# A window-attention kernel: the fourth projection's bank and the place of the second variance

**Profiler page.** How to read it: one execution, slowest core, us unless ns; L and a number is a source line. 1 busy time by engine, 2 the same in 40 slices (tenths; PEclk the granted TensorE clock), 3 DMA queues, 4 the chain that set the end, 5 groups by cost and what they waited for, 6 DMA issues and landing times.

```text
span 1288.5 us, 38471 instructions; the slowest of 8 cores (1282.4 to 1288.5 us)
## 1 busy us (share of the span) xinstructions
PE 1104.3 (86%) x16954; PEld 535.2 (42%) x16954; DVE 997.0 (77%) x1447; ACT 788.7 (61%) x1218; POOL 266.0 (21%) x135
## 2 busy tenths in 40 slices
PE   1467999999999999999999999999999999449873
PEld 0134353535353535353535454545444445113321
DVE  5235688888888888888888888888888888686642
ACT  0143757676767676767676767676666666327664
POOL 0202132313131313131313131313131310100000
PEclk9988999999999999999999999999999999679987
DMA  4000101010001000000000000000001000469896
GB/s 91 1 3 2 37 3 35 31 35 36 35 36 35 36 34 36 35 36 34 36 34 36 34 36 34 37 34 36 35 35 35 29 9 36 100 149 204 272 271 153
DMA packets 47753, 72.06 MB, mean 56 GB/s; under 512 B 8924, under 2 KB 43364, under 8 KB 43620
## 3 DMA queue, kind: packets, MB, share of 16 engines
q1 hardware_dynamic: 43900, 52.67, 15.0%
q10 hardware_dynamic: 3688, 16.93, 3.3%
HBM read 34.84 MB, written 33.62 MB: 53 GB/s over the span
## 4 chain that ended last, share of the span: by engine, by line
PE 65%; DVE 16%; SPq 6%; issue 4%; DMA 2%; ACT 2%; ACTq 1%; POOL 1%; DVEq 0%; POOLq 0%
PE ps L619 10%; PE ps L707 9%; PE ps L694 9%; PE ps L598 6%; PE ps L585 5%; SPq L366 4%; PE ps L634 4%; DVE mx L1110 4%; PE ps L553 4%; PE ps L524 4%; PE ps L480 3%; PE ps L537 3%; DVE f L1128 3%; PE ps L559 3%; PE ps L496 3%
## 5 line engine op out<-in xcount | busy, mean ns | idle before, releaser
L405 POOL TENSOR_TENSOR rstd<-var,half_neg 128x32 f32<-128x32 f32 x32 | 202.2, 6318 | 806.9 <-DVE var L1089 806.9
L900 ACT ACTIVATE rows_in<-ps 128x512 f32<-128x512 f32 x256 | 132.2, 602 | 123.8 <-PE ps L598 123.6
L949 ACT ACTIVATE rows_in<-ps,hidden 128x512 f32<-128x512 f32 x256 | 156.0, 688 | 72.5 <-PE ps L694 72.4
L1110 DVE TENSOR_REDUCE mx<-ps 128x8 bf16<-128x512 f32 x256 | 162.7, 683 | 45.9 <-PE ps L559 45.9
L1128 DVE SCALAR_TENSOR_TENSOR f<-x,channels,f 128x1024 f32<-128x1024 f32 x128 | 163.0, 1281 | 10.2 <-ACT f L923 4.9
L1128 DVE SCALAR_TENSOR_TENSOR rows_in<-rows_in,channels 128x1024 f32<-128x1024 f32 x128 | 164.0, 1281 | 6.7 <-DVE rows_in L1128 0.5
L694 PE MATMUL ps<-z,w 64*128 64x512 f32 x512 | 135.3, 640 | 9.7 <-DVE z L1179 8.8
L839 ACT ACTIVATE rows_in<-ps,vecs,qmask 128x512 f32<-128x512 f32 x128 | 99.6, 778 | 70.8 <-PE ps L524 70.0
L619 PEld LDWEIGHTS ps<-rows_in,v 128*64 128x64 f32 x4096 | 124.6, 138 | 22.3 <-issue 22.3
L619 PE MATMUL ps<-rows_in,v 128*64 128x64 f32 x4096 | 133.5, 223 | 0.4 <-DVE z L1228 0.4
L1228 DVE STREAM_TRANSPOSE z<-ps 128x1024 f32<-128x1024 f32 x64 | 79.9, 1248 | 60.9 <-PE ps L619 60.7
(11 more groups left out here) (193 smaller groups left out, 1522.1 us busy)
## 6 DMA issues: line engine op xcount, KB each, us to landing
rows_out<-in_x SPq DMA_DIRECT2D x16, 1024.0 KB, 5.5
out<-rows_out SPq DMA_DIRECT2D x56, 192.0 KB
rows_in<-y_scratch SPq DMA_DIRECT2D x10, 1024.0 KB, 9.6
y_scratch<-f ACTq DMA_DIRECT2D x8, 1024.0 KB, 4.3
y_scratch<-rows_in ACTq DMA_DIRECT2D x7, 1024.0 KB, 4.5
rows_in<-y_scratch SPq DMA_DIRECT2D x3, 896.0 KB, 15.6
rows_in<-y_scratch SPq DMA_DIRECT2D x3, 768.0 KB, 17.0
max_rows<-mx_t SPq DMA_DIRECT2D x128, 4.0 KB, 1.7
```

The costliest lines, as they stand in the source:

```text
L405: return tt(rstd[:], var[:], half_neg[:], ALU.pow).then_inc(S[signal], 1)
L900: actf(prob[:, o % 2, b, :], ps[:, s_bank + b, :], ACT.Exp).then_inc(S["exp_done"], 1)
L949: actf(hid[:, k % 2, j, :], ps[:, f_banks[j], :], ACT.Gelu, bias=b_1[:, j // 2:j // 2 + 1]).then_inc(S["gelu_done"], 1)
L1110: V.tensor_reduce(mx[:].rearrange("p (a c) -> p a c", c=32)[:, 2 * (j % 2):2 * (j % 2) + 2, c0:c0 + 4], ps[:, guard_bank(k, j // 2) + j % ...
```

**Starting point.**

| what | before |
|---|---|
| median of the runs | 1290.44 us |
| profiled execution, its own time | 1290.28 us |
| its span on the slowest core (8 cores: 1282.4 to 1288.5) | 1288.5 us |
| PE (TensorE matmul) busy | 1104.3 us, 86% |
| DVE (VectorE) busy | 997.0 us, 77% |
| ACT (ScalarE) busy | 788.7 us, 61% |
| POOL (GpSimd) busy | 266.0 us, 21% |
| mean granted TensorE clock, by core | 0.949 to 0.961 |
| chain that ended last | PE 65%, DVE 16%, issue 4% |

**Computes.**

```python
xn = _layernorm(x_hw, norm1_g, norm1_b)              # first norm, over 64 channels
qkv = windows_8x8(xn) @ qkv_w + qkv_b                # 4 heads of 16
attn = softmax(q @ k.T * scale + bias)
out = (attn @ v) @ proj_w + proj_b                   # the attention projection
x_hw = x_hw + out                                    # the residual
xn = _layernorm(x_hw, norm2_g, norm2_b)              # second norm
ffn = gelu(xn @ ffn_w1 + ffn_b1) @ ffn_w2 + ffn_w2_b
x_hw = x_hw + ffn + depthwise_conv3x3(x_hw)
# layer 1: tanh filter taps from the image's mean, 3x3 filter, low and high parts
```

**Patch.** Each of the four projections gets its bank from a list; the fourth goes to bank 5 (`g_bank + 1`) instead of bank 0. It waits for the tile's last exponential instead of the third residual, and the first guard's second half, which writes the same bank, waits for the fourth residual. On VectorE the variance of the second norm is computed ahead of the maxima of guard (1, 0) instead of behind them.

```diff
+        proj_banks = (proj_bank, proj_bank, proj_bank, g_bank + 1)
...
                 for s in range(2):
+                    if n == 0 and g and s:
+                        pe.wait_ge(S["x1_ready"], 4 * g)
                     if n and (k, hp) != (2, 0):
                         pe.wait_ge(S["guard_max"], 16 * g + n + s - (3 if k >= 2 else 1))
...
                     pe.wait_ge(S["o_ready"], OCTS * T + o + 1)
-                    if o:
+                    if o == OCTS - 1:
+                        pe.wait_ge(S["exp_done"], 16 * T + 16)
+                    elif o:
                         pe.wait_ge(S["x1_ready"], 4 * T + o)
...
-                    mm(ps[:, proj_bank, :], w_p, o_sb[:, o % 2, :], start=True, stop=True).then_inc(S["proj_mm"], 1)
+                    mm(ps[:, proj_banks[o], :], w_p, o_sb[:, o % 2, :], start=True, stop=True).then_inc(S["proj_mm"], 1)
...
                 V.tensor_tensor(by_window(x1_of(T)[:, 2:10, 1:257]),
-                                ps[:, proj_bank, :].rearrange("p (w r c) -> p w r c", w=8, r=WS),
+                                ps[:, proj_banks[q], :].rearrange("p (w r c) -> p w r c", w=8, r=WS),
...
                 next_max(0, 2, 3)
+                variance(second_norm(T), proj_bank)
                 next_max(1, 0, 1)
-                variance(second_norm(T), proj_bank)
                 late_taps(CUT + 4, HALF_TAPS)
                 next_max(1, 2, 3)
                 next_max(2, 0, 1)
```

**Outcome.** The kernel needs nearly the same time, 0.25% more.

The changed kernel takes 1293.76 us against 1290.55 us in the same session, medians of 12 runs each; the ratio is 1.0025, 95% interval 1.0015 to 1.0034. It is slower by 3.2 us, a third of the 9.5 us that were forecast. In some executions, whatever the kernel, the cores of a die run at a lower granted clock and take some 4 to 10% longer; all ratios here are of the other executions alone.

A forecast was written before the change was run, and what follows sets the result against it. VectorE, TensorE and GpSimd were taken to bound the kernel in turn between two attention rounds. A loss of 0.7 - 0.05 = 0.65 us in each of 14 to 15 tiles, about 9.5 us, gave 1299.5 us, range 1294 to 1304.

The forecast's parts named there:

- the 9.5 us that were forecast: Whole kernel: 0.65 us lost in each of 14 to 15 tiles, about 9.5 us; slower had chance 0.83.
- the forecast had 1.2: Guard (1, 1): its second half waits for the later maxima of guard (1, 0), so TensorE runs 1.2 us late.
- The forecast had 0.7: Splitting of rstd: it waits for the later maxima of guard 2 and begins near 600.3 instead of 599.64, 0.7 us later.
- About 0.05 us a tile are gained: Fourth projection's new bank: a tap holds VectorE until 584.43, so the fourth residual starts only some 0.05 us earlier.
- 0.7 - 0.05 = 0.65 us: Each of 14 to 15 tiles: 0.7 us lost by the later splitting, less 0.05 us gained by the bank.
- The splitting, which waited for GpSimd, now waits for these maxima: Splitting of rstd: guard 2's maxima, ending at 600.3, hold it, though GpSimd would be done at 599.4.
- The way to the other side: Guard 2's maxima still end before GpSimd; each tile keeps 0.2 and 0.05 us, giving 1287 us; faster had chance 0.07.

**Why the prediction was right in its direction and wrong in its size.**

- **The main cause of the outcome was named.** The kernel became 3.2 us slower (1.0025) mainly because VectorE now does the variance of the second norm ahead of two maxima that TensorE needs. The guards are cheap score products of the next tile; VectorE takes maxima of each, and guard (1, 1) can write its two banks only as the maxima of guard (1, 0) are taken. The variance, put ahead of these maxima, waits for statistics that TensorE computes only behind guard (1, 0). VectorE idles 1.85 us, in the second half of it with two maxima ready to be taken, and guard (1, 1) comes late: with the variance moved alone its last products start 1.09 us later than before, where the forecast had 1.2. With the variance moved alone the kernel was slower by 0.66% (0.45 to 0.88), and the splitting of rstd, the step that all of the feed-forward waits for, came 0.56 us later in each middle tile. The forecast had 0.7, so this term was a quarter too large. It had rounded 0.66 up, and had let the splitting begin where the maxima are recorded to end; it begins 0.08 us ahead of that (600.49 against 598.09 + 2.48 = 600.57). With the variance put between the two maxima in the changed kernel, variance and GpSimd start when they did in the change, the second maximum ends 0.60 us earlier, and so does the splitting begin. So the late maximum carries the loss, not the variance's own time.

- **"About 0.05 us a tile are gained" by the bank was the step that failed.** The bank lets the fourth projection start without waiting for the third residual (the addition of a quarter of the attention's output to the input). With the bank changed alone the splitting came 0.22 us earlier in each middle tile. The forecast compared the recorded end of the projection (584.48) with the recorded end of the tap that holds VectorE (584.43). But in the kernel before the fourth residual began 0.04 us after the projection's end (584.52), and in the changed kernel it begins at 584.85, 0.09 us ahead of the recorded end of the tap (583.67 + 1.27 = 584.94). The two compared ends thus stood 0.13 us too close, and the gain is 0.05 + 0.04 + 0.09 = 0.18 us; by the first maxima it is 0.22 us. The Trainium skill, in "Perfetto Trace Analysis", section "Per-instruction lifecycle: what the profiler-reported window actually captures", has VectorE's recorded end at the point where the memory has acknowledged the last bytes. A next instruction that starts 0.09 us ahead of such an end agrees with that.

- **The sum.** 0.7 - 0.05 = 0.65 us was forecast for a tile. Measured are 0.56 - 0.22 = 0.34 at the splitting, and 0.32 from tile to tile (65.13 against 64.81). From the first tile's mark (the fourth turning of the attention output on VectorE) to the last tile's the usual core needs 972.8 us instead of 967.7, that is 5.1 us more. The forecast's "about 9.5 us" is this term, nearly twice too large: over 14 tiles the bank's 0.17 us make 2.4 us of the difference, and the variance's 0.14 us make 2.0.

- **Nothing was forecast for the last tile, and it gave back 1.3 us.** From the last tile's mark to its splitting, 24.4 us became 23.1 on nearly every core. In the windows from 2 to 12 us behind the mark the granted clock of TensorE was 0.66 before and 0.83 after. With the variance moved alone, and the old bank, six cores had 0.82 or 0.83 and needed 23.1 to 23.3 us, and the two with 0.66 and 0.64 needed 24.2 and 24.3. So this goes with the clock and not with the bank; what moved the clock there was not tried. The two parts make 5.1 - 1.3 = 3.8 us. The medians have 3.2, and the two profiled spans 2.8 (1291.3 and 1288.5): what lies ahead of the first mark and behind the last splitting differs between the cores of one execution by up to 5 us (before) and 7 us (after), more than what is left.

- **"The splitting, which waited for GpSimd, now waits for these maxima" was right.** The wait of 0.45 us for GpSimd is gone. GpSimd was even faster than assumed, at 5.44 us instead of 6.41. A convolution tap, which VectorE had run as the power started, no longer stands there. With that tap moved behind two maxima in the kernel before, the power took 5.44 us as well, the splitting came 0.53 us earlier, and the kernel gained 0.54% (0.38 to 0.70). So GpSimd did end the wait before the change, by the tap's doing.

- **The way to the other side,** in which the maxima of guard 2 still end before GpSimd and the kernel takes 1287 us, did not come. After the change the splitting starts at 600.49 in the tile shown, and GpSimd is done at 598.76.

- **Not settled:** why TensorE falls to half its clock in more tiles in some kernels, in the feed-forward, which makes each of these tiles about 1 us longer. The changed kernel has one such tile on most cores, as before, so the 0.32 us a tile do not hang on it. With the bank alone it decided the outcome: 0.22 us less in a tile, 5 such tiles on most cores, ratio 0.9999. The wait of TensorE just ahead of the spread of rstd over the channels does not set their number by its length: it is 1.2 to 1.4 us before and with the bank alone (1 and 5 such tiles), and 0.6 to 0.8 us in the change and with the variance between the maxima (1 and 4). What sets it was not tried.

**What to carry to other kernels.**

Before an operation is moved ahead on an engine that works in order, find when its input is ready. If that is later than the work it jumps over, the engine idles, and everybody who waits for that work pays: here 0.2 us of an earlier start were bought with 1.1 us of TensorE. Splitting the work around it (one maximum ahead, one behind) took back 0.60 us in each tile, though not all: the maxima of guard 2 still start 17.43 us from the mark, where with the variance behind both they start after 16.94, and the splitting is only 0.04 us earlier than there (19.83 against 19.87). The larger gain, 0.54%, came from moving the tap away from the start of GpSimd's power; that edit together with the new bank was not run. And a gain that repeats in every tile is not yet a gain of the kernel: read the granted clock tile by tile before believing a sum.

**What the runs showed of the hardware.**

- GpSimd's power on 128x32 values takes 5.44 or 6.41 us, nothing between. On all cores of all six kernels it took 6.41 wherever a tap (SCALAR_TENSOR_TENSOR with two large inputs in SBUF) had started on VectorE some 0.16 us earlier, and 5.44 with maxima from PSUM or nothing there, in the first tile of the kernel before, for instance, which has no tap. The Trainium skill says in "SBUF — State Buffer", section "Who interferes with whom", that a VectorE instruction with two SBUF inputs contends with a GpSimd instruction that reads SBUF, and that the order of issue decides which of the two is blocked. The 0.97 us agree with it, as 1.1 us of the tap were left. A tap that began about 1 us into the power (594.35 in the changed kernel) took its usual 1.27 us and left the power at 5.44. The same section says that whoever issues first has the shared ports for the whole instruction; here the rows differ, as the tap was not held up for the 4.4 us that were left of the power. The block was seen only at the power's start.
- TensorE's clock fell to 0.50 in single tiles, in the feed-forward behind the waits for the spread, and each fall cost 0.9 to 1.2 us. The same waits passed in most tiles without it. The Trainium skill, in "TensorE: Matmul & The Clock Gate", section "What's actually happening", ties the clock to how busy the engine has been; the two levels agree with the rows.
